# Two attention blocks: the softmax reciprocals of most heads taken from a column layout

**Trace summary.** The page is one execution under the profiler, slowest core; times in us unless marked ns, Lnnn a source line. Parts: engine busy times, 40 slices in busy tenths (PEclk is TensorE's granted clock), DMA queues, the critical chain, the costliest instruction groups (busy, mean ns, idle before and its releaser), DMA issues.

```text
span 587.9 us, 11215 instructions
## 1 busy us (share of the span) xinstructions
PE 551.4 (94%) x4146; PEld 339.5 (58%) x4146; DVE 450.0 (77%) x787; ACT 344.8 (59%) x666; POOL 490.8 (83%) x238
## 2 busy tenths in 40 slices
PE   3889899999999999999999999899999999999996
PEld 3766444566765565466666566456666556555554
DVE  3587898778778898669778888788778788887534
ACT  3514556756666545756666645776666555665681
POOL 3414788989999998979999999889899999989891
PEclk9998999999999999999999999999999999999999
DMA  7441221223333421333313333331224432333002
GB/s 295 84 96 36 56 55 46 59 62 73 72 73 99 88 66 40 72 73 73 69 42 86 95 73 73 73 73 37 55 57 109 109 72 55 87 100 68 20 20 90
DMA packets 23302, 43.74 MB, mean 74 GB/s; under 512 B 5840, under 2 KB 14288, under 8 KB 23248
## 3 DMA queue, kind: packets, MB, share of 16 engines
q1 hardware_dynamic: 23152, 42.76, 29.4%
q10 hardware_dynamic: 96, 0.26, 0.2%
HBM read 4.33 MB, written 2.10 MB: 11 GB/s over the span
## 4 chain that ended last, share of the span: by engine, by line
PE 73%; DVE 15%; ACT 4%; issue 3%; POOL 2%; DMA 2%; POOLq 0%; SPq 0%; DVEq 0%; ACTq 0%
PE score_q L909 20%; PE acc L935 18%; PE score_t L892 16%; PE misc L963 11%; DVE max_part L654 7%; DVE rden L674 4%; PE acc L952 4%; POOL psums L502 2%; ACT probs L602 2%; DVE qk L761 1%; PE acc L963 1%; DMA probs<-in_w 1%; PE score_t L963 1%; ACT xn_hi L556 1%; DVE acc L682 1%
## 5 line engine op out<-in xcount | busy, mean ns | idle before, releaser
L654 DVE TENSOR_REDUCE max_part<-score_q 128x1 f32<-128x512 f32 x512 | 329.1, 677 | 101.0 <-PE score_q L909 100.2
L502 POOL TENSOR_TENSOR psums<-psums,probs 128x1024 f32<-128x1024 f32 x160 | 381.5, 2385 | 21.7 <-ACT probs L602 0.7
L602 ACT ACTIVATE probs<-score_t 128x512 f32<-128x512 f32 x496 | 280.0, 598 | 198.9 <-PE score_t L892 193.7
L909 PE MATMUL score_q<-k_stack,q_stack 96*128 96x512 f32 x512 | 219.7, 434 | 11.6 <-DVE max_part L654 9.5
L892 PE MATMUL score_t<-q_stack,k_stack 97*128 97x512 f32 x496 | 202.7, 411 | 5.0 <-ACT probs L602 4.9
L909 PEld LDWEIGHTS score_q<-k_stack,q_stack 96*128 96x128 f32 x512 | 96.8, 190 | 88.9 <-issue 36.2
L935 PE MATMUL acc<-probs,v_now 128*32 128x256 f32 x2048 | 138.1, 387 | 0.0
L892 PEld LDWEIGHTS score_t<-q_stack,k_stack 97*128 97x128 f32 x496 | 94.1, 191 | 39.8 <-ACT probs L602 25.8
L502 POOL TENSOR_TENSOR psums<-probs 128x1024 f32<-128x1024 f32 x32 | 76.4, 2386 | 40.8 <-ACT probs L602 38.1
L935 PEld LDWEIGHTS acc<-probs,v_now 128*32 128x32 f32 x2048 | 53.8, 109 | 64.1 <-issue 37.4
L674 DVE RECIPROCAL rden<-acc 128x128 f32<-128x128 f32 x62 | 58.5, 946 | 11.6 <-PE acc L952 11.6
(11 more groups left out here) (130 smaller groups left out, 381.5 us busy)
## 6 DMA issues: line engine op xcount, KB each, us to landing
q_stack<-qk_hi SPq DMA_DIRECT2D x64, 128.0 KB, 2.3
k_stack<-qk_hi SPq DMA_DIRECT2D x62, 128.0 KB, 2.4
attn<-head_out SPq DMA_DIRECT2D x124, 64.0 KB, 2.0
q_stack<-qk SPq DMA_DIRECT2D x32, 128.0 KB, 2.4
k_stack<-qk SPq DMA_DIRECT2D x32, 128.0 KB, 2.4
v_now<-v_next SPq DMA_DIRECT2D x6, 512.0 KB, 3.1
xs<-in_x SPq DMA_DIRECT2D x4, 512.0 KB, 6.8
probs<-in_w SPq DMA_DIRECT2D x4, 512.0 KB, 6.9
```

The lines of the kernel that those rows point to most:

```text
L502: nc.gpsimd.tensor_tensor(total, probs[:, 0, :] if a == 1 else total, probs[:, a, :], ALU.add).then_inc(sum_done, 1)
L602: nc.scalar.activation(probs[:, c, HALF * u:HALF * u + HALF], score_bank(i, h, c, u)[:, :], ACT.Exp, scale=SCALE).then_inc(exp_done, 1)
L654: nc.vector.tensor_reduce(max_part[:, h % 2, k:k + 1], score_q[(UNITS * h + k) % MAXBANKS][:, :], AX_X, ALU.max, negate=True).then_inc(max ...
L909: nc.tensor.matmul(score_q[g % MAXBANKS][:, :], q_stack[0:PARTS, slot, P * c:P * c + P], k_stack[0:PARTS, slot, HALF * u:HALF * u + HALF], ...
```

**Old kernel.**

| | us |
|---|---|
| median of the runs | 589.17 |
| profiled execution, its own time | 590.08 |
| its span in the trace | 587.9 |
| TensorE (PE) busy | 551.4 (94%) |
| VectorE (DVE) busy | 450.0 (77%) |
| ScalarE (ACT) busy | 344.8 (59%) |
| reciprocals, 128 x 128, 62 of them | 58.5, 946 ns each |
| maxima, 512 of them | 329.1, 677 ns each |
| low parts, 31 of them | 12.9, 416 ns each |
| high parts (ScalarE copies), 31 | 360 to 374 ns each |

**Reference program.**

```python
def attention(v, W, b, Wp, bp):           # 8 heads of 32 channels, 1,024 tokens
    q, k, val = split(W @ v + b)
    p = softmax(q.T @ k / sqrt(32))       # per head, 1,024 x 1,024
    return Wp @ (p @ val) + bp

x = x + attention(group_norm(x), ...L0...)
x = x + attention(group_norm(x), ...L1...)
```

**Patch.** In 26 of the 32 heads (all but the last head of each block and heads 5 and 6 of the last block) the reciprocals of a head are no longer taken from the bank. ScalarE copies the sums to SBUF; four transfers put one row of each quarter on 32 partitions, 8 numbers each; VectorE inverts 128 x 8 numbers; one transfer writes them to memory, and four read them back, each repeated on 32 partitions. The multiplication and the split of such a head, and its regrouping, move one head later, to the steps (2, 0), (2, 1) and (3, 0).

```diff
--- before.py
+++ after.py
@@ -108,6 +108,9 @@
 FIRST_TRANSPOSE_AT = 5
 DEN_AT, TRANSPOSE_AT, EVAC_MAX_AT, INVERT_AT, NORMALIZE_AT = 3, 2, (2, 1), [(4, 0), (5, 0)], (5, 1)
 HIGH_OUT_AT, LOW_OUT_AT = (6, 0), (6, 1)
+DEN_COPY_AT, INVERT_COLUMNS_AT = (4, 0), (6, 1)
+FAR_NORMALIZE_AT, FAR_HIGH_OUT_AT, FAR_LOW_OUT_AT = (2, 0), (2, 1), (3, 0)
+DEN_COLS = 1024 // 128
 WARM_UP = 9
 LAST_ORDER = [0, 2, 1, 3]
 
@@ -132,6 +135,17 @@
         return [(2, k)]
     step = UNITS * h + k
     return [(p // UNITS - h, p % UNITS) for p in range(pieces_sent(step), pieces_sent(step + 1))]
+
+
+def far(i, h):
+
+    return h != HEADS - 1 and not (i == ITERS - 1 and h >= HEADS - 3)
+
+
+def head_back(i, h, back):
+
+    n = HEADS * i + h - back
+    return (n // HEADS, n % HEADS) if n >= 0 else None
 
 
 def at_step(table, part, where):
@@ -175,6 +189,11 @@
         psums = sb("psums", [P, 2, T])
 
         rden = sb("rden", [P, TQ])
+
+        den_rows = sb("den_rows", [P, TQ])
+        den_cols = sb("den_cols", [P, DEN_COLS])
+        inverse_cols = sb("inverse_cols", [P, DEN_COLS])
+        inverse = nc.dram_tensor("inverse_denominators", (T,), F32, kind="Internal").ap()
         head_out = sb("head_out", [P, 2, 2, TQ], F32R)
         attn = sb("attn", [P, 2, CT, T], F32R)
         max_part = sb("max_part", [P, 2, UNITS])
@@ -242,6 +261,11 @@
         sum_done = sem("sum_done")
         den_mm = sem("den_mm")
         rden_done = sem("rden_done")
+        den_copied = sem("den_copied")
+        den_in = sem("den_in")
+        cols_done = sem("cols_done")
+        inverse_out = sem("inverse_out")
+        rden_in = sem("rden_in")
         head_done = sem("head_done")
         attn_in = [sem(f"attn_in{p}") for p in range(2)]
         out_mm = sem("out_mm")
@@ -252,6 +276,13 @@
 
             if value > 0:
                 eng.wait_ge(s, value)
+
+        def fars_before(i, h):
+
+            return sum(far(a, b) for a in range(ITERS) for b in range(HEADS) if HEADS * a + b < HEADS * i + h)
+
+        def nears_before(i, h):
+            return HEADS * i + h - fars_before(i, h)
 
         def head_rows(h):
             return (h // SLOTS, slice(D * (h % SLOTS), D * (h % SLOTS) + D))
@@ -392,6 +423,31 @@
                 wait_all((av_mm, CHUNKS * (HEADS * i + HEADS - 1) + 4 * (j + 1)), (v_evac, 4 * (i + 1) + 4))
                 sp.dma_start(v_now[:, 4 * j:4 * j + 4, :], v_next[:, 4 * j:4 * j + 4, :]).then_inc(v_in[j], 16)
 
+            def denominators_to_columns(i, h):
+
+                n = fars_before(i, h)
+                sp.wait_ge(den_copied, n + 1)
+                wait(sp, cols_done, n)
+                for j in range(QUARTERS):
+                    sp.dma_start(den_cols[D * j:D * j + D, :],
+                                 den_rows[D * j:D * j + 1, :].rearrange("o (p e) -> o p e", e=DEN_COLS)).then_inc(den_in, 16)
+
+            def inverse_to_rows(i, h):
+
+                n = fars_before(i, h)
+                sp.wait_ge(cols_done, n + 1)
+                wait(sp, rden_in, 64 * n)
+                sp.dma_start(inverse.rearrange("(p e) -> p e", e=DEN_COLS), inverse_cols[:, :]).then_inc(inverse_out, 16)
+
+            def inverse_back(i, h):
+
+                n = fars_before(i, h)
+                sp.wait_ge(inverse_out, 16 * (n + 1))
+                wait(sp, product_done, HEADS * i + h)
+                for j in range(QUARTERS):
+                    sp.dma_start(rden[D * j:D * j + D, :],
+                                 inverse[TQ * j:TQ * j + TQ].rearrange("(o t) -> o t", o=1).broadcast_to((D, TQ))).then_inc(rden_in, 16)
+
             def store(img, k):
 
                 sp.dma_start(out_view[img, :, k // 2, HALF * (k % 2):HALF * (k % 2) + HALF],
@@ -410,15 +466,17 @@
                         shift(i + 1, 0)
                     if h == HEADS - 1 and not last:
                         take_values(i, 0)
-                    if h == 0:
-                        if not first:
-                            regroup(i - 1, HEADS - 1)
-                    elif h == 2:
-
-                        regroup(i, 0)
-                        regroup(i, 1)
-                    elif h > 2:
-                        regroup(i, h - 1)
+                    done = head_back(i, h, 2)
+                    if done and far(*done):
+                        regroup(*done)
+                    done = head_back(i, h, 1)
+                    if done and far(*done):
+                        denominators_to_columns(*done)
+                        inverse_to_rows(*done)
+                    elif done:
+                        regroup(*done)
+                    if done and far(*done):
+                        inverse_back(*done)
                     if last and h == 3:
                         for k in range(4):
 
@@ -564,6 +622,13 @@
                 act.wait_ge(product_done, HEADS * i + h + 1)
                 wait(act, attn_in[h % 2], 64 * (4 * i + h // 2))
                 nc.scalar.copy(head_out[:, h % 2, 0, :], acc[h % 2][:, 0:TQ]).then_inc(head_high, 1)
+
+            def copy_denominators(i, h):
+
+                n = fars_before(i, h)
+                act.wait_ge(den_mm, HEADS * i + h + 1)
+                wait(act, den_in, 64 * n)
+                nc.scalar.copy(den_rows[:, :], acc[h % 2][:, TQ:2 * TQ]).then_inc(den_copied, 1)
 
             def first_keys():
 
@@ -610,8 +675,14 @@
                                     for a in range(2):
                                         if steps[a] == (h, c, u):
                                             normalize(i + 1, half, (i + 1) % IMAGES, a)
-                            if (c, u) == HIGH_OUT_AT and (h > 0 or not first):
-                                head_out_high(*((i, h - 1) if h > 0 else (i - 1, HEADS - 1)))
+                            done = head_back(i, h, 2)
+                            if (c, u) == FAR_HIGH_OUT_AT and done and far(*done):
+                                head_out_high(*done)
+                            done = head_back(i, h, 1)
+                            if (c, u) == DEN_COPY_AT and done and far(*done):
+                                copy_denominators(*done)
+                            if (c, u) == HIGH_OUT_AT and done and not far(*done):
+                                head_out_high(*done)
                             if (c, u) == ((FIRST_TRANSPOSE_AT, 1) if first and h == 0 else EVAC_MAX_AT):
                                 if h + 1 < HEADS:
                                     evac_max(i, h + 1)
@@ -673,10 +744,19 @@
                 where = misc if n == HEADS * ITERS - 1 else acc[h % 2]
                 nc.vector.reciprocal(rden[:, cols], where[:, TQ:2 * TQ][:, cols]).then_inc(rden_done, 1)
 
+            def invert_columns(i, h):
+                n = fars_before(i, h)
+                dve.wait_ge(den_in, 64 * (n + 1))
+                wait(dve, inverse_out, 16 * n)
+                nc.vector.reciprocal(inverse_cols[:, :], den_cols[:, :]).then_inc(cols_done, 1)
+
             def product(i, h):
                 n = HEADS * i + h
 
-                dve.wait_ge(rden_done, 2 * (n + 1))
+                if far(i, h):
+                    dve.wait_ge(rden_in, 64 * (fars_before(i, h) + 1))
+                else:
+                    dve.wait_ge(rden_done, 2 * (nears_before(i, h) + 1))
                 if n == HEADS * ITERS - 1:
                     dve.wait_ge(av_mm, CHUNKS * HEADS * ITERS)
                 nc.vector.tensor_tensor(acc[h % 2][:, 0:TQ], acc[h % 2][:, 0:TQ], rden[:, :],
@@ -802,8 +882,17 @@
                                     norm_second(i + 1)
                                 if here == VAR_AT:
                                     norm_var(i + 1)
-                            if h > 0 or not first:
-                                done = (i, h - 1) if h > 0 else (i - 1, HEADS - 1)
+                            done = head_back(i, h, 2)
+                            if done and far(*done):
+                                if (c, u) == FAR_NORMALIZE_AT:
+                                    product(*done)
+                                if (c, u) == FAR_LOW_OUT_AT:
+                                    head_out_low(*done)
+                            done = head_back(i, h, 1)
+                            if done and far(*done):
+                                if (c, u) == INVERT_COLUMNS_AT:
+                                    invert_columns(*done)
+                            elif done:
                                 if (c, u) in INVERT_AT:
                                     invert_half(*done, INVERT_AT.index((c, u)))
                                 if (c, u) == NORMALIZE_AT:
```

**Outcome.** The edit cost 4.9% of the run time.

The changed kernel takes 620.04 us (median of 4 runs, 616.25 to 624.20); the kernel before, beside it, 588.56 us. The recorded ratio is 1.0494 (95% interval 1.0447 to 1.0542); the two medians divided give 1.0535. Either way it is slower by some 5%. The profiled execution is the fastest of the four, 616.25 us, with a span of 614.0 us where before it was 587.9 us.

The account below looks back on a forecast made before the run. The prediction took TensorE, busy 94% of the span, to bound the heads. It summed 589 - 10 + 12 + 14 = 605, said 603 us for other slack, between 586 and 618, with slower at 0.78.

Parts of the forecast that it names:

- both places of the loss: Low part at TensorE's bank, 12 us; transfers sharing SyncE's queue at three image ends, 14 us.
- the three image ends: Last head of an image: SyncE sends values before the transfers, columns come near 324; 14 us for three images.
- TensorE's stand: Last head of an image: VectorE stands until the columns come near 324, and TensorE some 3 us of it.
- a late product: Image end: write to memory and four reads back come about 1.5 us late for the next product.
- The wait at the bank: Chunk 0's product with the values waits for the low part: some 0.45 us per head, 26 times, 12 us.
- The gain: TensorE's waits for row maxima (9.5 us) and exponentials (4.9 us) can come back; 10 us taken as gain.
- other slack: Whole kernel: other slack may take some of the summed 605 us, so 603 us is said.
- strongest rival: Bank waits hide behind queued work, columns come in time, only shortened waits remain: 580 us; faster was given 0.16.

**Why the prediction was wrong.**

The forecast was 603 us, between 586 and 618; measured were 620.04 us. Slower was right, and so were both places of the loss, but the loss came out at more than twice its size, 31.5 us instead of 14.

**Main cause of the slowdown: SyncE's order at the end of an image.** The prediction saw that in the last head of an image the send of the next values, which waits for TensorE, stands ahead of the transfers of the sums, and that VectorE would stand for the columns and TensorE behind it. It put 14 us on the three image ends. Shown: with the send of the values moved behind the transfers, and nothing else changed, the kernel took 601.68 us, a ratio of 1.0163 to the kernel before instead of 1.0494, so the order costs 18.4 us by the medians and 19.5 us by the ratios; in the traces the three stretches around the image ends fell from 67.9 to 49.3 us. The mechanism was right and the term too small. TensorE's stand was put at some 3 us and is 3.9 us. Then a late product, 1.5 us, was added behind it; the trace shows no such wait at these three image ends. What was missing is the clock: at the second image end TensorE goes on at half clock after its stand, with a mean of 0.64 of full speed over the next 9 us, and the stretch between transpositions is 23.5 us where it was 16.8 us. The Trainium skill (TensorE: Matmul & The Clock Gate, HAM oscillation — how this bites in real kernels) describes this pattern: a TensorE that waits long enough for a transfer starts its next work at the lower clock. On that, the trace agrees, with the 0.64 just given; here TensorE waits for VectorE, and VectorE for the transfer.

**The wait at the bank: the mechanism right, its sum in part luck.** For the low part of a head, moved to one step before TensorE needs its bank, the prediction gave 0.45 us in each of 26 heads and 12 us in all. The trace has 13.3 us in all, but in 17 heads: twelve waits of about 0.50 us, as forecast, and five of 1.1 to 2.2 us. With the low part one step earlier the wait is 2.6 us and the kernel takes 609.87 us, about 10 us less than the changed kernel.

**The gain: too large.** 10 us were credited to a lighter VectorE. With the reciprocals cut short in the old kernel (4 of the 128 columns of each half inverted in 25 heads) and nothing else changed, the time fell by 7.0 us, from 591.27 to 584.27 us: TensorE's waits for maxima fell by 4.9 of 9.5 us, but those for ScalarE's exponentials stayed, 5.1 us where they had been 4.9. The prediction had counted them as partly recoverable, though cutting the reciprocals did not shorten them.

**The step that failed most: the new path's own costs, put at nothing.** With both waits repaired the kernel still took 593.75 us, slower than before by a ratio of 1.0054, while short reciprocals alone are 7 us faster. So the new path itself (copies on ScalarE, later splits, nine transfers) eats 593.75 - 584.27 = 9.5 us, for which the forecast had no term. 4.8 us of it lie in the last block, from head 4's transposition on; the prediction looked only at ordinary heads and image ends. There VectorE waited 4.4 us for reciprocals read back and 3.4 us for columns, so the late product that was expected at the image ends came in the last block (in the changed kernel too, 4.3 us). TensorE's products also wait for ScalarE, 5.2 us in the kernel with both waits repaired, where the kernel before and the one with short reciprocals alone show no such wait. That these waits make up the 9.5 us is read from the traces; which part of the new path causes how much was not isolated.

**How the terms add up.** To the 591.27 us of the kernel before that ran beside these runs, the loss of 620.04 - 591.27 = 28.8 us is 26.3 us for the two waits together, plus 9.5 us for the rest of the new path, minus the 7.0 us gained. The forecast had 14 + 12 = 26 us for the two waits, nothing for the rest, 10 us of gain, and took off 2 us more for other slack, which no run shows. So the two waits came out right in sum by luck, one term too small and the other too large. The miss of 17 us is the 9.5 us left out, 3 us of gain too much, the 2 us of slack, and some 2 us by which the kernel before itself was slower on this occasion (591.27 instead of 589 us).

**The clock in the timed runs.** The trace shows the fastest of the four executions, 616.25 us at a mean granted clock of 0.981; the slowest took 624.20 us at 0.967. The difference of the mean clocks times the time estimates what it costs: (0.981 - 0.967) x 620 = 8.7 us, against 7.95 us measured. So by this estimate the 3.8 us between the traced execution and the median go with the clock.

The prediction's strongest rival, that the waits at the bank hide behind queued work and the columns come in time (580 us), failed on both: 13.3 us of bank waits and 24.0 us of VectorE's waits for columns are in the trace.

**What to carry to other kernels.**

Price a chain of small transfers by its place in the issuing engine's order, not by its own length: an earlier entry that waits for something else holds up all behind it, and here moving that one send gave back 18 to 20 us. And price the new path itself, also where no wait is foreseen: with the two waits repaired it still ate 9.5 us. Before trading an engine's busy time for transfers, cut the work short with nothing put in its place: here it shows that 38.8 us less of reciprocals (58.5 to 19.7 us) brings 7 us. When a result moves nearer to the point where its buffer is needed, look at which instruction of its engine it stands behind; one step here was worth about 10 us.

**What the runs showed of the hardware.**

Transfers of 1 KB from one partition to 32 partitions cost SyncE as much to issue (median 591 ns) as those of 64 KB (597 ns), and landed in 1.7 us against 2.0 us. Reads of 32 KB back from memory took less to issue, 415 ns in the median. The Trainium skill (DMA: Bandwidth & Descriptors, Issuing engines are not separate DMA queues) calls the time to initiate a transfer usually small beside the transfer itself. In this trace it is not: it is a third of the 1.7 us from the start of the issue to landing, and four issues took 2.47 us.

A single stand of TensorE of about 3.9 us at each image end was followed by a stretch at half clock at all three (mean clock 0.60 from 188 to 191.5 us, 0.50 from 332 to 337, 0.64 from 478 to 482); with the stand gone by reordering SyncE, the three took at most 16.5 us from transposition to transposition, at full clock. Such a stand is not the only thing ahead of a half clock: the kernel before has a mean of 0.68 from 234 to 239 us, with TensorE busy 3.25 of the 4 us before.
